# Attention and feed-forward on one core: exponentials read two PSUM banks in turn instead of a ring of three

**Trace summary.** The page is one execution under the profiler, slowest core; times in us unless marked ns, Lnnn a source line. Parts: engine busy times, 40 slices in busy tenths (PEclk is TensorE's granted clock), DMA queues, the critical chain, the costliest instruction groups (busy, mean ns, idle before and its releaser), DMA issues.

```text
span 879.5 us, 16797 instructions
## 1 busy us (share of the span) xinstructions
PE 793.7 (90%) x5068; PEld 252.8 (29%) x5068; DVE 760.1 (86%) x910; ACT 624.8 (71%) x1189; POOL 156.0 (18%) x231
## 2 busy tenths in 40 slices
PE   6458899999999999899989999999999999888886
PEld 3323422222222222222222222222222222235554
DVE  2458689999998999899989999998999997777777
ACT  3403368888887888788878878887888887864432
POOL 5311243520000000000000000000000250134443
PEclk9757779999999999999999999999999999999998
DMA  5423320110000000000000000000000000000001
GB/s 167 123 77 96 97 61 22 70 68 27 26 23 21 19 19 20 20 20 19 19 20 20 23 23 21 21 26 21 19 19 19 21 2 2 1 1 1 25 25 48
DMA packets 16869, 30.19 MB, mean 34 GB/s; under 512 B 4456, under 2 KB 12520, under 8 KB 16104
## 3 DMA queue, kind: packets, MB, share of 16 engines
q1 hardware_dynamic: 15688, 23.24, 8.1%
q10 hardware_dynamic: 1120, 6.29, 2.1%
HBM read 22.97 MB, written 5.77 MB: 33 GB/s over the span
## 4 chain that ended last, share of the span: by engine, by line
PE 65%; DVE 12%; issue 10%; ACT 7%; DMA 3%; SPq 1%; ACTq 1%; DVEq 0%; POOL 0%; POOLq 0%
PE ps L1051 25%; PE ps L1039 20%; PE ps L1005 9%; DVE mx L685 4%; ACT prob L564 4%; PE ps L1153 3%; PE ps L1168 2%; PE ps L978 2%; ACT acc_sb L553 2%; DMA k_pieces<-pck 1%; DVE rest L809 1%; DVE rest L805 1%; DMA kop<-k_pieces 1%; DVE attn L712 1%; DVE kop L765 1%
## 5 line engine op out<-in xcount | busy, mean ns | idle before, releaser
L685 DVE TENSOR_REDUCE mx<-ps 128x1 f32<-128x1024 f32 x512 | 603.7, 1220 | 44.6 <-PE ps L1005 35.5
L564 ACT ACTIVATE prob<-ps 128x512 f32<-128x512 f32 x1024 | 532.5, 603 | 120.7 <-PE ps L1039 114.5
L1039 PE MATMUL ps<-qop,kop 51*128 51x512 bf16 x1024 | 315.3, 386 | 23.1 <-ACT prob L564 12.5
L1051 PE MATMUL ps<-prob,vop 128*32 128x512 f32 x2048 | 275.5, 608 | 2.9
L1005 PE MATMUL ps<-kop,qop 48*128 48x512 f16 x1024 | 263.1, 394 | 13.5 <-DMA kop<-k_pieces 12.2
L1039 PEld LDWEIGHTS ps<-qop,kop 51*128 51x128 f16 x1024 | 78.0, 94 | 364.2 <-ACT prob L564 312.6
L402 POOL TENSOR_TENSOR mpc<-mx,zeros 128x16 bf16<-128x16 f32 x32 | 7.1, 222 | 547.8 <-DVE mx L685 547.8
L1005 PEld LDWEIGHTS ps<-kop,qop 48*128 48x128 bf16 x1024 | 52.4, 94 | 84.6 <-DVE mx L685 62.7
L1051 PEld LDWEIGHTS ps<-prob,vop 128*32 128x32 f32 x2048 | 41.9, 108 | 63.1 <-issue 44.1
L1153 PE MATMUL ps<-qop,upT 128*128 128x512 f16 x128 | 48.6, 379 | 9.4 <-DVE rest L805 9.3
L1153 PE MATMUL ps<-qop,upT_fine 128*128 128x512 f16 x128 | 48.5, 379 | 0.0
(11 more groups left out here) (107 smaller groups left out, 430.3 us busy)
## 6 DMA issues: line engine op xcount, KB each, us to landing
qop<-q_pieces SPq DMA_DIRECT2D x64, 192.0 KB
q_pieces<-pcs SPq DMA_DIRECT2D x16, 192.0 KB, 3.4
fraw<-in_L_ffn_W_up ACTq DMA_DIRECT2D x2, 1024.0 KB, 8.3
xr<-in_L_attn_x SPq DMA_DIRECT2D x4, 512.0 KB, 7.6
fraw<-in_L_ffn_W_gate ACTq DMA_DIRECT2D x2, 1024.0 KB, 4.9
fraw<-in_L_ffn_W_down ACTq DMA_DIRECT2D x2, 1024.0 KB, 7.4
kop<-k_pieces SPq DMA_DIRECT2D x8, 192.0 KB
out<-kop SPq DMA_DIRECT2D x3, 512.0 KB, 2.9
```

The lines of the kernel that those rows point to most:

```text
L564: nc.scalar.activation(prob[:, t % PSLOTS, :], ps[:, 4 + slot_of(t) % 3, :], ACT.Exp, scale=SCALE).then_inc(prob_done, 1)
L685: v.tensor_reduce(mx[:, c % 2, p:p + 1], ps[:, 2 * (p % 2):2 * (p % 2) + 2, :], AX.XY, ALU.max, negate=True).then_inc(max_done, 1)
L1039: pe.matmul(ps[:, 4 + slot_of(t) % 3, :], kop[rows, b, HG * hg + j, key:key + P], qop[rows, c, j, :], start=True, stop=True).then_inc(scor ...
L1051: pe.matmul(ps[VW * j:VW * (j + 1), ACC, :], vop[:, b, key_tile(t), HG * hg + j, :], prob[:, t % PSLOTS, :], start=(group == 0), stop=(gro ...
```

**Timings so far.**

| | before |
|---|---|
| time, median of 3 runs | 881.12 us (880.65 to 881.57) |
| profiled execution, its own time | 882.05 us |
| profiled execution, span | 879.5 us |
| TensorE matmul busy | 793.7 us (90%) |
| VectorE busy | 760.1 us (86%) |
| ScalarE busy | 624.8 us (71%) |
| row maxima, VectorE, L685, 512 of | 1220 ns, 603.7 us in all |
| exponentials, ScalarE, L564, 1024 of | 603 ns, 532.5 us in all |
| idle time of ScalarE before exponentials | 120.7 us |
| granted TensorE clock, 240 to 720 us | 1.00 |

**Reference program.**

```python
q = x @ Wq.T                                   # (2, 1024, 256)
k, v = x @ Wk.T, x @ Wv.T                      # (2, 1024, 64)
qh = q.reshape(b, s, 4, 8, 8)
kh, vh = k.reshape(b, s, 8, 8), v.reshape(b, s, 8, 8)
scores = einsum('bsqhd,bthd->bqhst', qh, kh) * 8 ** -0.5
probs = softmax(scores, axis=-1)
a_dot = einsum('bqhst,bthd->bsqhd', probs, vh)
...
x = layernorm(x + a_dot * (1 - w) + a_mem * w)
x = layernorm(x + ffn(x))
```

**Modification.** Tile t now goes to bank 4 + t % 2, and its score waits for the exponential of tile t - 2. Bank 6 holds only the transposes. These wait until VectorE has read the ones of the round before out of bank 6 (`misc_read`, now called ahead of them for the last round's reads), in place of the wait for the exponential of tile 17; the tiles that came after the transposes in the ring no longer wait for VectorE.

```diff
         ACC, MISC_SLOT, SEL0, BOUND_BANK = 7, 20, 64, 6
-        MISC = 4 + MISC_SLOT % 3
+        MISC = 6
...
-        def slot_of(t):
-
-            return t + (t >= MISC_SLOT)
+        def exp_bank(t):
+
+            return 4 + t % 2
...
-                    nc.scalar.activation(prob[:, t % PSLOTS, :], ps[:, 4 + slot_of(t) % 3, :], ACT.Exp,
+                    nc.scalar.activation(prob[:, t % PSLOTS, :], ps[:, exp_bank(t), :], ACT.Exp,
                                          scale=SCALE).then_inc(prob_done, 1)
...
             def misc_read(i, c):
 
-                if exists(i, c, 1):
-                    pe.wait_ge(mt_copied, 4 * i + c + 2)
-                if not is_first(i, c):
-                    pe.wait_ge(sel_used, 4 * i + c)
+                pe.wait_ge(mt_copied, 4 * i + c + 1)
+                if not (isinstance(i, int) and 4 * i + c < 2):
+                    pe.wait_ge(sel_used, 4 * i + c - 1)
...
-                before = slot_of(t) - 3
-                if before == MISC_SLOT:
-                    misc_read(i, c)
-                elif before >= 0 or not is_first(i, c):
-                    pe.wait_ge(prob_done, TILES * q + before + 1 - (before > MISC_SLOT))
-                pe.matmul(ps[:, 4 + slot_of(t) % 3, :], kop[rows, b, HG * hg + j, key:key + P],
+                if t >= 2 or not is_first(i, c):
+                    pe.wait_ge(prob_done, TILES * q + t - 1)
+                pe.matmul(ps[:, exp_bank(t), :], kop[rows, b, HG * hg + j, key:key + P],
                           qop[rows, c, j, :], start=True, stop=True).then_inc(score_b, 1)
...
                     if HG * (tb + 1) == MISC_SLOT:
-                        pe.wait_ge(prob_done, TILES * (4 * i + c) + MISC_SLOT - 2)
+                        misc_read(i, c)
                         if not is_first(i, c):
                             select(*at(i, c, -1))
                         if exists(i, c, 1):
                             turn_max(*at(i, c, 1))
```

**Forecast.** The prediction took VectorE and the loop through ScalarE and TensorE to bound each group at 2.39 us. The loop's extra 0.49 us, 8 groups, 32 rounds, gave 125 us: 881 + 125 = 1006 us, range 985 to 1020.

**After the run.**

| | before | after |
|---|---|---|
| time, median | 880.88 us (880.01 to 881.57, 4 runs) | 1022.9 us (1022.61 to 1031.77, 4 runs) |
| profiled execution, its own time | 882.05 us | 1022.86 us |
| profiled execution, span | 879.5 us | 1020.3 us |
| TensorE matmul busy | 793.7 us (90%) | 820.6 us (80%) |
| VectorE busy | 760.1 us (86%) | 762.1 us (75%) |

What follows compares the result with a forecast made beforehand.

Steps and rivals of the forecast that it cites:

- That the loop binds, and grows by one exponential: Attention group: the loop through ScalarE and TensorE sets the pace and gains 0.49 us, from 2.39 to 2.88 us.
- The other way out that was named: Attention: two banks suffice, VectorE alone binds, only the transposes' stall goes, 0.75 us per round: 857 us; faster had chance 0.02.
- That the save of the accumulator costs more and the transposes less, and that these cancel: Two special groups per round: the copy adds somewhat more than 0.49 us, the transposes less; together about no net change.
- That VectorE bound as tightly as the loop before the change: Attention group before: VectorE reduces back to back, two maxima of 1.197 us, 2.39 us, the same as the loop.
- That nothing else changes, so that 125 us is the sum: Whole attention: nothing else in the loop gets shorter; 8 x 0.49 = 3.9 us per round, 32 rounds, 125 us.
- The range of 985 to 1020 us: Whole kernel: the span given around the predicted 1006 us, with chance 0.96 for slower.

**Why the prediction had the cause right and the size too small.**

The kernel went from 880.88 to 1022.9 us, ratio 1.1637 (1.1574 to 1.17). The main cause is the nearer wait that a ring of two banks needs: the fourth score of a group waits for the group's second exponential instead of its first. That lies in the loop that already set the pace (exponential, fourth score, product with V, next first score, next exponential), so an ordinary group takes 2.88 us instead of 2.39, and a round of eight groups 24.11 us instead of 20.13. The kernel before with nothing changed but this wait, its three banks and its transposes left alone, took 1025.98 us, ratio 1.1639 (1.1595 to 1.1682).

- **That the loop binds, and grows by one exponential: right.** From the starts of one group in the trace before, a group was forecast at 2.39 + 0.49 = 2.88 us, 0.49 us being the step from one exponential to the next, and 2.88 us was measured. With the product with V cut to half its columns in every second group of the changed kernel, those groups fell to 2.45 us: V is in the loop. The other way out that was named, that two banks suffice and VectorE alone sets the pace (857 us), did not come: VectorE now stands still for 0.52 us in an ordinary group.
- **That the save of the accumulator costs more and the transposes less, and that these cancel: right.** The group in which ScalarE copies the accumulator out of PSUM went from 2.56 to 3.37 us, 0.81 us more; the one at the transposes of sums and maxima from 3.15 to 3.47 us, 0.32 us more. A round was forecast to grow by 3.9 us and grew by 3.98 us (20.13 to 24.11 us).
- **That VectorE bound as tightly as the loop before the change: wrong.** Its maxima, read as 1.197 us each, were held at that distance by the loop. With half the product with V left out in every second group, the kernel before took 854.88 us, and its maxima started 1.146 us apart, 2.29 us a group. That this did not move the forecast was luck: the loop grew on top of its own 2.39 us. A row of instructions without a listed gap had been taken for an engine at its limit, although in the kernel before its starts alternate by 1.14 and 1.25 us.
- **That nothing else changes, so that 125 us is the sum: this is the step that failed.** The sum priced every group at TensorE's full clock. The rounds without a disturbance alone were nearly as forecast: 32 x 3.98 us is 127 us, which would have given 1008 us. But TensorE now waits longer in every group (in a round it is busy 20.0 of 24.11 us, before 19.6 of 20.13), and where it has still less to do the granted clock fell: in the last round, which has no maxima to prepare, it was 0.57 on average from 887 to 915 us, where before the change it was 1.00, and a product with V took 1.93 instead of 1.07 us. With 20 matmuls that nobody reads put into that stretch the clock stayed at 1.00, and the stretch from the last maxima to the feed-forward stage took 42.57 instead of 51.02 us: 8.45 us are the clock, and without them the time would have been some 1014 us. The kernel with these matmuls took 1013.54 us in the profiled run and 1016.8 us in the median. By the estimate from single rounds, the clock took some 3 us more in three rounds in which ScalarE starts late.
- **The range of 985 to 1020 us: 2.9 us too low at its upper end.** It held room for a loop shorter than forecast, and little for a lower clock.

The Trainium skill, in "TensorE: Matmul & The Clock Gate", section "A second HAM failure mode: psum-queue depth-cycling", tells of a kernel that cycles through PSUM banks and whose TensorE so often idles briefly between groups of matmuls that its clock swings between the two levels, while the median matmul keeps its full-speed duration. The traces here agree in part: the median score matmul is 386 ns before and after, and the mean granted clock went from 0.956 to 0.945. But it did not swing in every round: in the undisturbed rounds it stayed at 1.00, and it fell in a few stretches.

What stays open: the 8.45 us come from one profiled run of either kernel, and the 3 us are an estimate from rounds that were not changed by an experiment. Of the 140.8 us between the two profiled executions, 30 rounds at 3.98 us make 119.4 and the stretch after the last maxima 15.5; of the other 5.9 us some 3 are the clock by that estimate, and the rest was not taken apart. Why ScalarE starts some 2 us late in five rounds without a wait that the profile shows, and why the clock fell after three of these starts and not after the other two, is not known. One run of the changed kernel took 1031.77 us at a granted clock of 0.928, the other three 1022.6 to 1023.0 us at 0.945; where that run lost its clock is not known.

**What to carry to other kernels.**

When buffers are taken from a ring, write down the loop through the engines that the ring closes and count how many instructions of the consumer lie between the wait and the release: here the one place less added one of them, an exponential of 0.49 us from start to start, to every turn of the loop. It cost its full length because that loop already set the pace; if another engine's limit were higher, only what goes beyond that limit would show. An engine shown without gaps is not thereby the one that binds: compare the distance of its starts with the shortest that it reaches anywhere. And where a change makes TensorE wait more, leave room on the slow side of the range for its clock, above all in stages where it has little other work.

**What was not expected of the hardware.**

Less work on TensorE brought back much less time than its rounds promised. In the changed kernel with half the product with V left out in every second group, the granted clock was 0.867 over the run (one run), with one whole round at 0.50 (31.72 us, against 22.39 us at full clock) and eight more at 0.71 to 0.76, so that 55 us of shorter rounds brought 13 us. The kernel before lost little clock to the same cut: 0.941 to 0.953, against 0.956. And work added where TensorE idles gave time back: 20 matmuls that nobody reads took 8.45 us out of the stretch between the last maxima and the feed-forward stage. Runs of the same kernel also scatter with the clock: with three banks and the wait alone moved, they took 1021.84 to 1029.9 us at granted clocks of 0.943 to 0.932.
